# Sharing a late normalisation and its tap products between three engines, and splitting the tail of the last image by pixel halves

### What does this kernel compute?

```python
def _gn(v, G=32, eps=1e-05):
    g = v.reshape(B_, G, C_ // G, H_, W_)
    m = jnp.mean(g, axis=(2, 3, 4), keepdims=True)
    s = jnp.var(g, axis=(2, 3, 4), keepdims=True)
    return ((g - m) / jnp.sqrt(s + eps)).reshape(v.shape)
...
    # layer 3, state space: 192 channels x 16 states, scanned over 1024 pixels
    def step(h, inp):
        u_t, d_t, B_t, C_t = inp
        dA = jnp.exp(d_t[..., None] * A)
        h = dA * h + (d_t * u_t)[..., None] * B_t[:, None, :]
        y_t = jnp.einsum('bdn,bn->bd', h, C_t)
    y = ys.transpose(1, 2, 0) + D[None, :, None] * x_conv
    y = y * jax.nn.silu(z_gate.transpose(0, 2, 1))
    out = jnp.einsum('bdl,cd->bcl', y, W_out)
...
    # layer 4: 5x5 filters that each pixel computes for itself, 8 heads
    f = jnp.einsum('bcij,cf->bijf', sx, filt_w)
    f = f.reshape(b, ho, wo, K, K, HEADS)
    out = jnp.einsum('bhgklij,bijklh->bhgij', patches, f)
...
x = x + _L2_conv_ref(_gn(x), ...)
x = x + _L3_conv_ref(_gn(x), L3_conv_filt_w)
```

### What does the change do?

For the first image, the scale of the last normalisation is computed by GpSimd as a power of -0.5 and not by a square root on ScalarE and a reciprocal on VectorE; ScalarE, not VectorE, writes the normalised pixels and their halo copies, one step earlier. GpSimd forms 14 of the 25 tap products instead of 10, and 12 of them in scan steps instead of 4; the products begin one step earlier. ScalarE copies both halves of the first image's sums.

For the second image, the last state product, the last sum over states, the gate, the output product and the statistics are done by halves of 512 pixels, and the output product's first channel half is computed ahead. Ten pairs of products are added, the last on VectorE. The first image's last four tap sums stand later in TensorE's order, the residual earlier, and the pixel rows that need no halo are transposed first.

```diff
-POOL_HC = [(4, 14, 19), (5, 9, 21)]
+POOL_HC = [(4, 14, 19), (2, 5, 9)]
-POOL_TAPS = [(3, 7, 11, 15, 19, 20, 21, 22, 23, 24), ()]
-PAIR_TAPS = [(), (1, 3, 6, 8, 11, 13, 16, 18)]
-
-TAPS_AT = [[15 + n * 9 // 19 for n in range(19)] + [NSCAN + q for q in (0, 3, 5, 5, 9, 9)], [13] * TAPS]
-PIXELS_AT = [(11, 11, 12, 12, 13, 13, 14), (11,) * 7]
-RESIDUAL_AT = (15, 13)
-SUMS_AT, STORE_AT = 12, 14
+POOL_TAPS = [tuple(range(0, 23, 2)) + (23, 24), ()]
+PAIR_TAPS = [(), (2, 4, 7, 9, 12, 14, 17, 19, 22, 24)]
+VECTOR_PAIRS = (24,)
+
+ROW_GROUPS = ((0, 1, 2), (1, 0, 2))
+
+TAPS_AT = [[14 + n * 10 // 23 for n in range(23)] + [NSCAN] * 2, [13] * TAPS]
+ADDS_AT = [[step + 1 for step in TAPS_AT[0][:21]] + [NSCAN + q for q in (6, 6, 13, 13)], [13] * TAPS]
+PIXELS_AT = [(10, 10, 11, 11, 12, 12, 13), (11,) * 7]
+SHIFT_AT = (12, 13)
+RESIDUAL_AT = (14, 9)
+SUMS_AT, STORE_AT = 13, 14
...
-        8: [("var3", 0, 1)],
+        7: [("var3", 0, 1)],
...
+                def before_last():
+                    shared(t, s_hc, POOL_HC, b - 1, NSCAN - 3)
+                    shared(t, s_hc, POOL_HC, b - 1, NSCAN - 2)
+                    for h in range(2):
+                        last_sums(h, (NSCAN - 3, NSCAN - 2))
+                    wait(t, s_yg, b - 1, 1)
+                    for h in range(2):
+                        wait_bank(t, use, "out", h)
+                        nc.tensor.matmul(use.bank("out", h)[0:C, :], env["wout"][:, 0, :], uf[0][:, half(h)], start=True, stop=False)
+                def last_round():
+                    t.wait_ge(s_last_state, 1)
+                    last_sums(0, (NSCAN - 1,)).then_inc(s_last_sum, 1)
+                    shared(t, s_hc, POOL_HC, b - 1, NSCAN - 1)
+                    last_sums(1, (NSCAN - 1,)).then_inc(s_y.sem, 1)
...
-                    for n in taps_of(b - 2, NSCAN + q - 1) if b >= 2 else []:
+                    for n in steps_at(ADDS_AT[b - 2], NSCAN + q) if b >= 2 else []:
                         add_tap(b - 2, n)
...
+                def norm_pixels(af):
+                    a.wait_ge(zeroed, 4 * 16)
+                    a.wait_ge(s_scale, 4)
+                    inner, above, below = slice(HALO, HALO + SB), slice(0, HALO), slice(SB + HALO, SH)
+                    for dst, rows, src, at, done in ((inner, slice(0, RB), slice(0, SB), slice(0, RB), g3["normed"]),
+                                                     (above, slice(1, RB), slice(SB - HALO, SB), slice(0, RB - 1), s_halo),
+                                                     (below, slice(0, RB - 1), slice(0, HALO), slice(1, RB), s_halo)):
+                        nc.scalar.activation(xw[:, dst, rows, :]..., af[:, src, at, :]...,
+                                             ACT.Identity, scale=st3[:, 18:19], bias=st3[:, 20:21]).then_inc(done.sem, 1)
...
-                    if tail and q == 8:
+                    if tail and not scan and q == 8:
                         deviation("var3", st3)
+                    if tail and scan and q == 9:
+                        norm_pixels(acc[1 - par])
...
+            def norm_scale(use):
+                wait_read(p, use, "var3", 0)
+                p.wait_ge(s_scale, 1)
+                nc.gpsimd.tensor_tensor(st3[:, 18:19], st3[:, 17:18], minus_half[:], ALU.pow).then_inc(s_scale, 1)
...
+                def last_gated():
+                    for h in range(2):
+                        if h:
+                            wait(v, s_y, d, ROUNDS)
+                        else:
+                            v.wait_ge(s_last_sum, 1)
+                        ins = nc.vector.tensor_tensor(uf[1][:, half(h)], py[0:DC, half(h)], gate1[1 - par][:, half(h)], ALU.mult)
+                        ins.then_inc(s_yg.sem if h else s_last_gated, 1)
...
+                    if paired(d, n) and n in VECTOR_PAIRS:
+                        wait_product(v, d, n)
+                        add_pair(nc.vector, d, n).then_inc(s_vector_pair, 1)
...
-                        if d and q == SUMS_AT:
-                            sums_out(v, nc.vector.tensor_copy, d - 1, 0)
```

More of the change, by code:

```diff
@@ L337, in gn_statistics, with aggregate @@
     ch.link(nc.vector.bn_stats(st[:, 6:12], src[:, HALF:L]))
+    aggregate(nc, g, st)
+def aggregate(nc, g, st):
     nc.vector.memset(st[:, 19:20], 0.0)
@@ L1184, in stage_c @@
         dstk = [ctx.enter_context(nc.sbuf_tensor(f"dstk{j}", [DC, L], F32R)) for j in range(4)]
-        eps = early.take([C, 1])
+        eps, minus_half = (early.take([C, 1]) for n in range(2))
         st2, st3 = env["st2"], early.take([C, 24])
@@ L1247, in stage_c @@
         s_yg = Signal(sem("gated_done"), 2)
+        s_last_state, s_last_sum, s_last_gated = sem("last_state_half"), sem("last_sum_half"), sem("last_gated_half")
         s_halo = Signal(sem("halo_done"), 2)
+        s_scale = sem("gn3_scale")
         s_ring = Signal(sem("inv_ring_filled"), RINGS)
@@ L1348, in tap_product, with add_pair @@
                 tap_filters(d, n).unsqueeze(3).broadcast_to([128, SB, HEADS, C // HEADS]), ALU.mult)
+        def add_pair(engine, d, n):
+            a, z = tapped[(d * TAPS + n - 1) % NP], tapped[(d * TAPS + n) % NP]
+            return engine.tensor_tensor(z[:], z[:], a[:], ALU.add)
         def steps_at(steps, q):
@@ L1363, in inv_ring, with group_rows @@
             return pd_all[:, m * HALF:(m + 1) * HALF]
+        def group_rows(d, n):
+            at = 5 * ROW_GROUPS[d][n]
+            return slice(at, min(SH, at + 5))
         def inv_sum(d, half):
@@ L1526, in turn @@
                         sp.dma_start(inside, I["inside"]).then_inc(s_inside, 16)
-                    if tail and q == 13:
+                    if tail and q == SHIFT_AT[b - 1]:
                         shift(b - 1)
@@ L1583, in ysum, with last_sums @@
                 mm.then_inc(s_y.sem, 1)
+            def last_sums(h, tiles):
+                for q in tiles:
+                    g = SCAN[q][1]
+                    mm = nc.tensor.matmul(py[32 * (g // 4):32 * (g // 4) + 32, half(h)], env["ysel"][:, g % 4, :], hs[q % 6][:, half(h)],
+                                          start=False, stop=(g % 4 == 3))
+                return mm
             def turn(b, use, front=False, scan=False, tail=False):
@@ L1599, in fill @@
                     if name == "out":
-                        if h == 0:
+                        if b == B and h == 0:
+                            t.wait_ge(s_last_gated, 1)
+                        elif b == B or h == 0:
                             wait(t, s_yg, b - 1, 2)
-                        for c in range(2):
+                        for c in (1,) if b == B else range(2):
                             mm = nc.tensor.matmul(dst[0:C, :], env["wout"][:, c, :], uf[c][:, half(h)], start=(c == 0), stop=(c == 1))
@@ L1626, in product @@
                 def product(name, h, i):
-                    if name not in ("conv0", "conv1"):
+                    if name not in ("conv0", "conv1") and not (b == B and name == "out"):
                         wait_bank(t, use, name, h)
@@ L1685, in pixels @@
                         wait(t, g3["normed"], d, 1)
+                    if n == ROW_GROUPS[d].index(0):
                         wait(t, s_halo, d, 2)
@@ L1694, in pixels @@
                     if n < 3:
-                        for i, row in enumerate(range(5 * n, min(SH, 5 * n + 5))):
+                        rows = group_rows(d, n)
+                        for i, row in enumerate(range(rows.start, rows.stop)):
                             mm = nc.tensor.transpose(dst[:, i * C:(i + 1) * C], xw[:, row].rearrange("p r j -> p (r j)"), env["eye"][:])
@@ L1715, in add_tap @@
                         return
-                    if paired(d, n):
-                        t.wait_ge(s_pair.sem, tap_count(d, n, paired))
+                    if paired(d, n) and n in VECTOR_PAIRS:
+                        t.wait_ge(s_vector_pair, VECTOR_PAIRS.index(n) + 1)
+                    elif paired(d, n):
+                        t.wait_ge(s_pair.sem, tap_count(d, n, lambda e, m: paired(e, m) and m not in VECTOR_PAIRS))
                     else:
@@ L1746, in turn @@
                     products = use.steps.get(q, [])
+                    if tail and not scan and q == 0:
+                        before_last()
                     for n in steps_at(PIXELS_AT[b - 1], q) if tail else []:
@@ L1750, in turn @@
                         residual(b - 1)
-                    for n in taps_of(b - 2, NSCAN + q - 1) if b >= 2 else []:
+                    for n in steps_at(ADDS_AT[b - 2], NSCAN + q) if b >= 2 else []:
                         add_tap(b - 2, n)
-                    for n in taps_of(b - 1, q - (1 if scan else 0)) if tail else []:
+                    for n in steps_at(ADDS_AT[b - 1], q) if tail else []:
                         add_tap(b - 1, n)
@@ L1757, in turn @@
                         ysum(b, (q - YLAG) // 3)
-                    if tail and q == (3 * (ROUNDS - 1) + YLAG) % NSCAN:
```

(74 more changed lines are left out.)

5 lines of the change are left out of this document (3 added, 2 removed).

### Where does the old version spend its time?

One profiled execution on the slowest core, in us unless ns is written; L12 is line 12 of the kernel. 1 busy time (PEld: TensorE's weight loads), 2 busy tenths in 40 slices (PEclk: granted clock), 3 DMA queues, 4 the chain that ended last, 5 costly groups with the idle time before them and its releaser, 6 DMA issues.

```text
span 496.3 us, 4365 instructions; the slowest of 8 cores (487.1 to 496.3 us)
## 1 busy us (share of the span) xinstructions
PE 383.0 (77%) x1429; PEld 180.4 (36%) x1429; DVE 365.8 (74%) x430; ACT 202.1 (41%) x280; POOL 177.3 (36%) x103
## 2 busy tenths in 40 slices
PE   2429999997588799995699856667356797889897
PEld 2105445432347432782232212212113443334653
DVE  3676737778675603449968998789898999994592
ACT  2555825888421326461437643561143412110100
POOL 0200002123100000080552694943545568791370
PEclk9999959999789798957789976966865898999899
DMA  7760510003000002867344797648153965000610
GB/s 166 174 148 1 130 30 0 1 24 92 1 1 0 1 0 64 220 162 184 82 105 113 166 260 167 153 102 214 51 131 81 258 172 140 0 0 1 179 41 33
DMA packets 17169, 47.77 MB, mean 96 GB/s; under 512 B 4749, under 2 KB 6443, under 8 KB 16927
## 3 DMA queue, kind: packets, MB, share of 16 engines
q1 hardware_dynamic: 17147, 47.49, 38.4%
HBM read 31.69 MB, written 2.62 MB: 69 GB/s over the span
## 4 chain that ended last, share of the span: by engine, by line
DVE 26%; PE 23%; issue 8%; ACT 5%; POOL 1%; DMA 1%; POOLq 0%; DVEq 0%; SPq 0%; ACTq 0%
DVE delta_rows L1956 12%; PE spare L1592 5%; DVE late L1345 5%; PE ysum L1581 3%; PE ysum L1723 2%; DVE late L1403 2%; PE ysum L173 2%; DVE late L1956 2%; PE delta_rows L151 2%; PE spare L1723 1%; PE delta_rows L1744 1%; ACT L1854 1%; ACT delta_rows L1854 1%; DVE early L1982 1%; PE spare L1603 1%
## 5 line engine op out<-in xcount | busy, mean ns | idle before, releaser
L1387 POOL TENSOR_TENSOR late<-late,early 128x1024 f32<-128x1024 f32 x45 | 110.8, 2478 | 131.0 <-PE ysum L1581 66.5
L1956 DVE TENSOR_TENSOR_SCAN delta_rows<-delta_rows,late 128x1024 f32<-128x1024 f32 x42 | 96.1, 2288 | 20.3 <-ACT delta_rows L1854 17.6
L1854 ACT ACTIVATE delta_rows<-delta_rows,w_nega 128x1024 f32<-128x1024 f32 x48 | 52.0, 1088 | 121.9 <-PE delta_rows L1744 121.8
L1744 PE MATMUL delta_rows<-dstk,w_sel 96*128 96x512 f32 x96 | 44.2, 547 | 45.6 <-DVE late L1403 41.1
L1403 DVE TENSOR_TENSOR late<-delta_rows,early 128x1024 f32<-128x1024 f32 x42 | 51.4, 1223 | 1.4
L1744 PEld LDWEIGHTS delta_rows<-dstk,w_sel 96*128 96x128 f32 x96 | 18.2, 225 | 78.7 <-DVE late L1403 50.2
L1581 PE MATMUL ysum<-late,w_ysel 128*32 128x512 f32 x192 | 39.3, 743 | 0.7 <-DVE late L1403 0.7
L1723 PE MATMUL spare<-late,w_wconv 128*128 128x384 f32 x80 | 30.5, 520 | 4.0 <-DVE late L1345 4.0
L1592 PE MATMUL spare<-early,w_wconv 96*96 96x512 f32 x64 | 31.7, 651 | 1.7 <-DVE early L1976 1.7
L923 PE MATMUL h<-early,late 128*96 128x512 f32 x48 | 29.1, 691 | 4.5 <-DVE late L585 4.5
L597 DVE SCALAR_TENSOR_TENSOR early<-early,late,h 96x512 f32<-96x512 f32 x24 | 17.7, 737 | 14.5 <-ACT early L812 14.3
(11 more groups left out here) (233 smaller groups left out, 672.9 us busy)
## 6 DMA issues: line engine op xcount, KB each, us to landing
late<-du_scratch SPq DMA_DIRECT2D x48, 512.0 KB, 5.2
dstk<-early SPq DMA_DIRECT2D x16, 192.0 KB, 4.4
early<-late SPq DMA_DIRECT2D x21, 128.0 KB, 2.4
late<-late SPq DMA_DIRECT2D x4, 567.0 KB
early<-bc_scratch SPq DMA_DIRECT2D x4, 512.0 KB, 7.2
late<-late SPq DMA_DIRECT2D x4, 504.0 KB, 5.1
du_scratch<-early SPq DMA_DIRECT2D x4, 384.0 KB, 3.9
late<-late SPq DMA_DIRECT2D x2, 697.5 KB, 6.9
```

The lines of the kernel that those rows point to most:

```text
L1387: engine.tensor_tensor(hs[q % 6][:], du[q % 3][:], bst[par][:], ALU.mult).then_inc(s_dbu[k].sem, 1)
L1744: mm = nc.tensor.matmul(pd[q % 2][:, half(h)], sel, dstk[j][:, half(h)], start=True, stop=True)
L1854: nc.scalar.activation(pd[q % 2][:], pd[q % 2][:], ACT.Exp, scale=env["nega"][:, c * NG + g:c * NG + g + 1]).then_inc(s_da.sem, 1)
L1956: nc.vector.tensor_tensor_scan(state(img, q)[:], pd[q % 2][:], hs[q % 6][:], 0.0, ALU.mult, ALU.add).then_inc(s_h.sem, 1)
```

### How long did it take before?

| what | before |
| --- | --- |
| median of 3 runs | 501.35 us (497.62 to 509.11) |
| profiled execution | 498.38 us |
| its span on the slowest core | 496.3 us (the 8 cores: 487.1 to 496.3 us) |
| mean granted TensorE clock of that core | 0.865 |
| PE / DVE / ACT / POOL busy | 77% / 74% / 41% / 36% |
| scan tile on VectorE | 2288 ns, 42 records |
| multiplication by C on VectorE | 1223 ns, 42 records |
| last scan of the second image ends | 445.1 us |
| normalisation statistics of the second image end | 455.8 us |
| its first and last tap product | 464.13 us, 486.7 us |
| last copy of the sums starts | 492.88 us |

### Did it help?

Faster: a run takes 4.1% less time than it did.

The changed kernel takes 0.9593 of the time before, with a 95% interval of 0.9537 to 0.9649. That is 20 us of 499.6 us, the median of what are now four runs of the kernel before, so about 479 us. The median of the four runs of the changed kernel is 482.46 us (476.17 to 486.64 us); in two of them, the profiled one among these, some cores ran at a lower granted clock, and the ratio rests on the other two, of 476.17 and 478.49 us.

A forecast was written before the change was run, and what follows sets the result against it. VectorE was taken to pace the second image's scan, with a serial chain and the last tap sums behind it. Savings of 4 + 2.5 + 5.4 + 2.6 = 14.5 us took 501.35 to 487.0 us, range 481 to 494.

The forecast's parts named there:

- the sum for the second image's scan: Second image's scan: 4 us off VectorE for normalisation and halo copies, plus 2.5 us for fewer tap products.
- The tail: Behind the second image's scan: 5.4 us off the serial chain and 2.6 us off the last tap sums.
- VectorE paces the scan, and the normalisation with its halo copies goes: 4 us.: Second image's scan: normalisation (2.29 us) and halo copies (2.28, 0.24 us) move from VectorE to ScalarE, counted as 4 us.
- Four tap products fewer on VectorE give 2.5 us of 5.6, since the other 11 will be held up more often.: Second image's scan: VectorE forms 11 tap products, not 15; 2.5 us of 4 x 1.4 us saved, GpSimd holding up the rest.
- The four tap matmuls ahead of the output product cost 1.49 us.: Serial chain behind the scan: it loses four tap matmuls ahead of the output product, 1.49 us.
- Half the output product ahead of time and the overlap by halves give 3.1 us.: Serial chain: first channel half of the output product computed early, 1.8 us; overlap by pixel halves, about 1.3 us.
- Tap matmuls ahead of the transposes cost 0.8 us.: Serial chain: it loses 0.8 us of the 2.69 us of tap matmuls ahead of the transposes.
- Two sums fewer give 2.6 us at the end.: Last image's tap sums: 15 sums, not 17, at 1.33 us each; TensorE keeps up with VectorE, 2.6 us less.
- The strongest way to the other side: GpSimd becomes the limit.: Scan: late GpSimd inflow products make VectorE wait, losing 16 us, ending at 503 us; chance 0.03 of over 2% slower.

### Why was the prediction right in its direction, and too small in its sum?

The main cause of the gain is work taken from VectorE in the second image's scan, the stage that VectorE paces (56.87 of 58 us busy in the tap steps of the changed kernel). From its first tile to its last, that scan fell from 122.8 to 112.2 us, by 10.6 us; the last image's tail behind it fell by 6.7 us. With the tap products shared as before, everything else changed, the kernel took 487.8 us, 0.9795 of the time before instead of 0.9593, and from the first tile of the second scan to the end 10.9 us more than the changed kernel (167.0 against 156.1). With the normalisation put back on VectorE it took 4.7 us more there (160.8). With the tail whole again 4.5 us were lost there, and with eight pairs again 3.9 us.

These losses add to more than the 17.0 us gained. The old sharing among the new parts costs more than it did in the kernel before: its tap steps took 61.9 us, against 58.4 us before and 55.0 us in the changed kernel. And 0.6 to 0.8 us of each loss lies in the scan's first eight steps, in which three of these edits change nothing and the fourth one small instruction: 40.1 to 40.3 us there, 39.5 us in the profile of the changed kernel.

The forecast was 487.0 us and a range of 481 to 494 us. The median of all four runs, 482.5 us, lies in that range, but the ratio of 0.9593 gives about 479 us, just below it. Faster by over 2%, at a chance of 0.70, was right. What failed is the sum for the second image's scan: 4 us for the normalisation and 2.5 us for the tap products were counted, 6.5 us, and 10.6 us came. It put the steps ahead of the normalisation at nothing (2.1 us came), counted the normalisation 0.9 us low, and took 3.1 us off the tap products for a reason that didn't show. The tail was counted at 8.0 us and gave 6.7 us, with one term in it that was wrong. Step by step:

- "VectorE paces the scan, and the normalisation with its halo copies goes: 4 us." Right, and a little low: tiles 8 to 10 of the second scan fell from 11.1 to 6.2 us, 4.9 us, all that these instructions had taken on VectorE (4.86 us). ScalarE needed 2.11 us and was done 0.35 us before its next exponential could start, so nothing came back as a wait. With this part alone undone, 10.4 us were measured.
- "Four tap products fewer on VectorE give 2.5 us of 5.6, since the other 11 will be held up more often." This step failed in its reason, and its size was low. The 11 products took 16.2 us, 1.47 us each, against 21.6 us for 15, 1.44 us each; five of 11 took over 1.2 us, and six or seven of 15 before. So 5.4 us went. Of these, 1.2 us went back to a C product that VectorE now forms in these steps and 0.8 us to waits, and 3.4 us remained. That this lies near 2.5 us is luck. Being held up is a matter of phase, that is of when one engine starts against the other, and not only of how busy the other one is: in the changed kernel with its new constant column elsewhere GpSimd's product was 0.36 us slower, and the same 11 products took 12.9 us.
- "The four tap matmuls ahead of the output product cost 1.49 us." This step failed. They stood on the chain only because TensorE ran them while VectorE formed the gate product, 1.22 us, which the output product needs anyway. With the new order of sums kept and the tail whole, this stage took 10.6 us against 10.7 before: 0.1 us.
- "Half the output product ahead of time and the overlap by halves give 3.1 us." Right: undoing both cost 2.9 us, 10.6 against 7.7 us.
- "Tap matmuls ahead of the transposes cost 0.8 us." The stage fell from 8.4 to 7.7 us, which fits; no run undid this part alone. In the chain 2.69 us of tap matmuls gave way to 1.87 us of the residual.
- "Two sums fewer give 2.6 us at the end." Right, and a little low: the wait behind the last product fell from 6.2 to 3.2 us, and with eight pairs again it was 6.2 us.
- Left out of the forecast: 2.1 us in steps 0 to 8 of the second scan (41.6 to 39.5), where the diff only moves one C product to GpSimd. It also takes one new constant column, which moves the B and C tiles by 4 bytes, and GpSimd's inflow product takes 2.00 us and not 2.36. Nobody had intended this. With that column put elsewhere 1.5 of the 2.1 us were gone (41.0 us); other kernels with the column as in the changed one took 40.1 to 40.3 us, so the shift is worth 0.7 to 1.5 us here. The whole kernel showed no gain from it, for in the tap steps the quicker product cost 3.2 us by its phase (55.0 against 51.8): 0.9598 without the shift, 0.9593 with it.
- "The strongest way to the other side: GpSimd becomes the limit." It didn't: it was busy 46.73 of 58 us in the tap steps, and VectorE waited 1.1 us in 55.0 us.

The stages give 18.0 us with the first image's scan; the ratio gives 20.3 us. The 2 us between them lie within its interval (17.5 to 23.1 us), and their cause stays open.

### What carries over to other kernels?

An instruction that stands on the chain of waits is worth its time only if nothing else would fill the place: look at what the next one on the same engine waits for, here a gate product on another engine, before its time, here 1.49 us, is counted. Where VectorE and GpSimd both work from SBUF, count VectorE's instructions and not only their bare time: each may cost a full wait for GpSimd's current one (2.71 us where 0.95 was needed), and taking four products away saved 5.4 us where their bare time was 3.8 us. When all parts of a change are small, sum them by stages of the trace over all cores; the run to run spread here (476 to 487 us) hides most of them.

### What did the runs show of the hardware?

- One 4-byte shift changed GpSimd's speed. A product of two 128 x 1024 fp32 tiles took 2.36 us when both inputs and the output started, by the order in which the kernel lays out its tiles, at a multiple of 16 bytes, and 2.00 us when one input started 4 bytes past it. One unused column in the kernel before was enough (mean 2478 to 2076 ns), and taking the column elsewhere in the changed kernel brought the slow rate back (2484 ns). GpSimd's pair sums, 128 x 768 in 1.82 us or 2.37 ns an element, run near the slow rate of 2.30 ns. Its tap products of the same size, in which one input is a broadcast, took 1.50 us where not held up, 1.95 ns an element, with and without the shift. Whether a shift would quicken the pair sums wasn't tried, nor which remainders are the good ones.
- Two engines on shared access can fall into step. With rounds of 4.5 us on both, seven or eight of 11 VectorE products of 0.95 us cost 1.1 us; with a quicker GpSimd four of the 11 cost 2.2 to 2.7 us, and the stretch took 55.0 instead of 51.8 us. Here a faster neighbour made the pacing engine slower.
- VectorE's small operations are held up as well. The normalisation and halo copies took 0.81, 0.26 and 0.25 us with GpSimd idle, and 2.50, 1.94 and 0.25 us beside it.
